# A graph network in one launch: index work moved out of the opening, and the decoder's stages split and reordered

### Which function is being tuned?

```python
def step(h, w):                                  # 5 GRU layers, 6250 nodes, 128 features
    m = h @ w
    agg = segment_sum(m[src], dst, n_nodes)      # 100000 edges
    gi, gh = agg @ gru_wih.T + gru_bih, h @ gru_whh.T + gru_bhh
    ...                                          # r, z, n
    return (1.0 - z) * n + z * h
h = relu(x @ enc_w1.T + enc_b1) @ enc_w2.T + enc_b2
...
out = sigmoid(relu(relu(h) @ dec_w1.T + dec_b1) @ dec_w2.T + dec_b2)
x = layernorm(x + out)
def layer(h, W, b):                              # twice, 128 -> 256 -> 128
    return relu((h + segment_sum(h[src], dst, n) / max(count, 1)) @ W + b)
x = layernorm(x + layer(layer(x, W1, b1), W2, b2))
```

### What was edited?

The two last chunks of each layer's gathers are left out (178 in place of 180). The fields of the chunks (`chunk_fields`), their transposition on TensorE and the copies to `idxT` and `dstT` move from the opening to chunks 1 and 3 of the first half, the first two one-hot tiles to chunks 5 and 6. `powers` and the first messages come one batch earlier in the opening, and the seven stores of their rows are issued from SP's queue. In layer 6's start the last strip's `hid` and `y` stand one chunk earlier. The decoder's `dec2` is split: the normalisation becomes `dec2n`, the split into parts with the store of the rows `x1r`. For strip 4 `dec2n` stands behind the sums of strip 6, and for strip 6 `dec2` stands in the chunk of `dec1`.

```diff
-FIELDS2, MIDS, POWERS, COLUMNS2, M0_AT, M0_LAG, M0_KEPT = 0, 1, 2, 2, 4, 2, 5
+MIDS, POWERS, M0_AT, M0_LAG = 2, 1, 3, 2
+FIELDS2, COLUMNS2 = (0, 1), (0, 3)
...
+CHUNKS = GT * NCH - 2
+CHUNK_ROWS = (TPS * NCH, CHUNKS - TPS * NCH)
...
-    "decode": {n: at(n - 1, sums=0, gates0=0, gates1=1, dec1=3, dec2=4, x1T=6) for n in range(1, 4)},
+    "decode": {n: at(n - 1, sums=0, gates0=0, gates1=1, dec1=3, dec2=4, dec2n=4, x1r=6, x1T=6) for n in range(1, 4)},
...
-PLANS["decode"].update({4: at(3, sums=0, gates0=0, gates1=1, dec1=2, dec2=2, x1T=4) + at(5, sums=4, gates0=5, gates1=6),
-                        5: at(4, sums=0) + at(5, dec1=0, dec2=1) + at(4, gates0=2, gates1=3) + at(5, x1T=4) + at(4, dec1=5, dec2=6),
-                        0: at(6, sums=0) + at(4, x1T=1) + at(6, gates0=1, gates1=2, dec1=3, dec2=4, x1T=6)})
+PLANS["decode"].update({4: at(3, sums=0, gates0=0, gates1=1, dec1=2, dec2=2, dec2n=2, x1r=4, x1T=4) + at(5, sums=4, gates0=5, gates1=6),
+                        5: at(4, sums=0) + at(5, dec1=0, dec2=1, dec2n=1) + at(4, gates0=2, gates1=3) + at(5, x1r=4, x1T=4) + at(4, dec1=5, dec2=6),
+                        0: at(6, sums=0) + at(4, dec2n=0, x1r=1, x1T=1) + at(6, gates0=1, gates1=2, dec1=3, dec2=3, dec2n=3, x1r=4, x1T=6)})
...
-                       5: at(4, sums=0, hid=1, y=3), 0: at(6, sums=0, hid=1, y=2)})
+                       5: at(4, sums=0, hid=1, y=3), 0: at(6, sums=0, hid=0, y=1)})
...
-    clock, begun, issued, used, plan = 0.0, 20.0 if layer == 0 else None, [], [], {}
+    clock, begun, issued, used, plan = 0.0, 24.0 if layer == 0 else None, [], [], {}
...
+            for t in range(STRIPS):
+                of = m_rows[0][:, t * TPS:(t + 1) * TPS, :, :].rearrange("p t h f -> p t (h f)")
+                to = rows_d[0][row_tiles(t), :].rearrange("(t p) x -> p t x", p=P)
+                sp.wait_ge(s["m0_lo"], t + 1)
+                sp.dma_start(to, of).then_inc(s["rows_out"], 16)
             half_store(0)
...
-                if n >= M0_AT + M0_KEPT:
-                    rows_store(n - M0_AT - M0_KEPT + 1, n - M0_AT - M0_KEPT, 0)
...
-            for t in range(BUILT[0] - M0_AT - M0_KEPT, STRIPS):
-                rows_store(t + 1, t, 0)
...
                 if stage == "dec2":
                     act.wait_ge(s["o_set"], i + 1)
                     act.activation(x1_s, x1_s, ACT.Sigmoid).then_inc(s["sig_set"], 1)
+                if stage == "dec2n":
                     deviation(i)
-                if stage == "x1T":
+                if stage == "x1r":
                     high(q, layer, strip, s["x1_set"], i + 1, x1_s, X1_SCALE)
...
                     if i < STRIPS - 1:
                         x_load(TURN[i + 1])
+                if stage == "x1T":
                     act.wait_ge(s["x1T_ps_set"], i + 1)
...
                     clear_rows()
+                if stage == "dec2n":
                     dve.wait_ge(s["sig_set"], i + 1)
...
-                if stage == "x1T":
+                if stage == "x1r":
                     low(q, layer, strip, x1_s, X1_SCALE)
...
-                    if u == 0 and c in (2, 4):
-                        edge_onehot(c // 2 - 1)
+                    if (u, c) == FIELDS2:
+                        chunk_fields()
                     if u == 0 and c == 3:
                         h_low(0)
+                    if (u, c) == COLUMNS2:
+                        dve.wait_ge(s["cols2_ps"], 1)
+                        dve.tensor_copy(idxT[:, 0:CHUNKS], banks[:, 6, 0:CHUNKS]).then_inc(s["idx_set"], 1)
+                        dve.wait_ge(s["idx_set"], 2)
+                        clear_rows()
+                    if u == 0 and c > 4:
+                        edge_onehot(c - 5)
...
-                    pe.wait_ge(s["idx_set"], 2)
                     pe.wait_ge(s["scales_set"], 1)
```

More of the change, by code:

```diff
@@ L150, in gather_plan @@
             chunks = []
-            while begun is not None and len(used) < GT * NCH:
+            while begun is not None and len(used) < CHUNKS:
                 i = len(used)
@@ L179, in tile_ends, with used_by @@
     before, after = due(layer, n, c)
-    return [i // NCH for i in before + after if i % NCH == NCH - 1]
+    return [i // NCH for i in before + after if i % NCH == NCH - 1 or i == CHUNKS - 1]
+def used_by(layer, j):
+    return layer * CHUNKS + min((j + 1) * NCH, CHUNKS)
 class Steps:
@@ L467, in tiles_kept @@
                     if 0 < to < 7:
-                        hot_load(to, tile, (layer * GT + j + 1) * NCH)
+                        hot_load(to, tile, used_by(layer, j))
+            for t in range(STRIPS):
[3 more added lines that the diff above has]
+                sp.dma_start(to, of).then_inc(s["rows_out"], 16)
             half_store(0)
@@ L524, in _ @@
             pool.wait_ge(s["pad_out"], 16)
-            for i, r in enumerate((TPS * NCH, (GT - TPS) * NCH)):
+            for i, r in enumerate(CHUNK_ROWS):
                 pool.indirect_dma_start(near2[0:r, i * P:(i + 1) * P], None, keys_d.rearrange("(a b) -> a b", b=1),
@@ L534, in gathers @@
                 pool.wait_ge(s["rows_out"], 16 * STRIPS * (layer + 1))
-                for i in range(GT * NCH):
-                    n = layer * GT * NCH + i
+                for i in range(CHUNKS):
+                    n = layer * CHUNKS + i
                     if n >= SLOTS and n % 2 == 0:
@@ L595, in rows_store @@
             def rows_store(count, strip, layer):
-                act.wait_ge(s["m0_lo"] if layer == 0 else s["lo_set"], count)
+                act.wait_ge(s["lo_set"], count)
                 of = m_rows[layer % 2][:, strip * TPS:(strip + 1) * TPS, :, :].rearrange("p t h f -> p t (h f)")
@@ L610, in _ @@
                     m0_high(n - M0_AT)
-                if n >= M0_AT + M0_KEPT:
-                    rows_store(n - M0_AT - M0_KEPT + 1, n - M0_AT - M0_KEPT, 0)
-                if n == COLUMNS2:
-                    act.wait_ge(s["cols2_ps"], 1)
-                    act.activation(dstT[:, :], banks[:, 7, 0:GT * NCH], ACT.Copy).then_inc(s["idx_set"], 1)
-            for t in range(BUILT[0] - M0_AT - M0_KEPT, STRIPS):
-                rows_store(t + 1, t, 0)
             def by(layer):
@@ L628, in tiles_out @@
                         continue
-                    act.wait_ge(s["edge_used"], (layer * GT + j + 1) * NCH)
+                    act.wait_ge(s["edge_used"], used_by(layer, j))
                     if 0 < layer < 6:
@@ L784, in _ @@
                                 evict(batch)
+                        if layer == 0 and (n, c) == COLUMNS2:
+                            act.wait_ge(s["cols2_ps"], 1)
+                            act.activation(dstT[:, 0:CHUNKS], banks[:, 7, 0:CHUNKS], ACT.Copy).then_inc(s["idx_set"], 1)
                     if layer == 4 and n == 0:
@@ L1021, in _ @@
                     m0_low(n - M0_AT - M0_LAG)
[L1022 to L1026, removed]
             def leading(u):
@@ L1034, in edge_onehot @@
                     dve.wait_ge(edge_hot_out[j % 2], 16 * (j // 2))
-                dve.tensor_tensor(edge_hot[:, j % 2, :].rearrange("p (k d) -> p k d", d=P),
-                                  dstT[:, j * NCH:(j + 1) * NCH].unsqueeze(2).broadcast_to((P, NCH, P)),
-                                  iota_h[:, :, 0].unsqueeze(1).broadcast_to((P, NCH, P)), ALU.is_equal).then_inc(s["edge_set"], 1)
+                m = min(NCH, CHUNKS - j * NCH)
+                dve.tensor_tensor(edge_hot[:, j % 2, 0:m * P].rearrange("p (k d) -> p k d", d=P),
+                                  dstT[:, j * NCH:j * NCH + m].unsqueeze(2).broadcast_to((P, m, P)),
+                                  iota_h[:, :, 0].unsqueeze(1).broadcast_to((P, m, P)), ALU.is_equal).then_inc(s["edge_set"], 1)
             def clear_rows():
@@ L1043, in _ @@
                 m0_low(t)
-            dve.wait_ge(s["m0_lo"], STRIPS)
-            clear_rows()
             counted = work[0:WROWS, 0, 0:PWIN * P // 2].bitcast(f16).rearrange("p (g j) -> p g j", j=P)
@@ L1444, in _ @@
                     m0(n - M0_AT)
[L1445 to L1452, removed]
             pe.wait_ge(s["parts_lo"], 2)
@@ L1544, in gathered @@
                 j, k = divmod(i, NCH)
-                use = layer * GT * NCH + i
+                use = layer * CHUNKS + i
                 slot = use % SLOTS
@@ L1558, in gathered @@
                 pe.matmul(edge_ps, edge_rows[:, slot, 0:F], marks, start=k == 0, stop=False, skip_group_check=True)
-                pe.matmul(edge_ps, edge_rows[:, slot, F:2 * F], marks, start=False, stop=k == NCH - 1, skip_group_check=True).then_inc(s["edge_used"], 1)
+                pe.matmul(edge_ps, edge_rows[:, slot, F:2 * F], marks, start=False, stop=k == NCH - 1 or i == CHUNKS - 1, skip_group_check=True).then_inc(s["edge_used"], 1)
             def gates(q, b):
@@ L1683, in _ @@
                             first_dense(n, c)
+                            if (n, c) == COLUMNS2:
+                                pe.wait_ge(s["bits2_set"], 2 * len(THIRDS) + 1)
```

(7 more changed lines are left out.)

### Where does the old version spend its time?

How to read it: one execution, slowest core, us unless ns; L and a number is a source line. 1 busy time by engine, 2 the same in 40 slices (tenths; PEclk the granted TensorE clock), 3 DMA queues, 4 the chain that set the end, 5 groups by cost and what they waited for, 6 DMA issues and landing times.

```text
span 2248.0 us, 33511 instructions
## 1 busy us (share of the span) xinstructions
PE 2115.8 (94%) x13610; PEld 1326.1 (59%) x13610; DVE 841.2 (37%) x1638; ACT 505.2 (22%) x639; POOL 1329.0 (59%) x1285
## 2 busy tenths in 40 slices
PE   5699999999999999999999999999989999799994
PEld 2566666666666566666666665666655555455552
DVE  6787877543334322233122332333442101102133
ACT  4455655411112111122111221222321001000000
POOL 2077775037776177770777716777303777647774
PEclk8799999999999999999999999999999999899997
DMA  4354455365555555545556455665545665667763
GB/s 131 109 161 143 135 172 153 94 218 177 173 184 135 179 187 180 188 126 175 181 184 191 137 175 164 201 187 164 147 151 173 217 218 168 199 206 237 247 203 75
DMA packets 208285, 384.70 MB, mean 171 GB/s; under 512 B 33071, under 2 KB 146093, under 8 KB 207998
## 3 DMA queue, kind: packets, MB, share of 16 engines
q1 hardware_dynamic: 103606, 250.13, 33.9%
q0 software_dynamic: 41040, 84.20, 14.2%
q10 hardware_dynamic: 63480, 48.15, 6.9%
HBM read 314.93 MB, written 67.44 MB: 170 GB/s over the span
## 4 chain that ended last, share of the span: by engine, by line
PE 79%; DVE 7%; POOL 5%; issue 3%; DMA 3%; ACT 1%; ACTq 0%; POOLq 0%; DVEq 0%
PE banks L1458 49%; PE banks L1481 7%; POOL scratch L539 5%; PE banks L1565 4%; PE banks L1566 4%; PE banks L1567 4%; PE banks L1558 3%; PE banks L1559 3%; PE banks L1425 2%; PE banks L1598 2%; DMA scratch<-m_rows,idxT 2%; DVE arena L959 1%; PE banks L1648 1%; PE banks L1641 1%; DVE scratch L1035 1%
## 5 line engine op out<-in xcount | busy, mean ns | idle before, releaser
L539 POOL DMA_INDIRECT scratch<-m_rows,idxT x1260 | 1311.7, 1041 | 857.9 <-issue 470.5
L1458 PE MATMUL banks<-ring,arena 128*128 128x448 fp8e3 (+1 forms) x3234 | 639.9, 356 | 8.0 <-DVE gate_in L1111 8.0
L1458 PE MATMUL banks<-ring,parts 128*128 128x448 fp8e3 (+1 forms) x3234 | 640.4, 356 | 2.4 <-ACT arena L740 2.1
L1458 PEld LDWEIGHTS banks<-ring,arena 128*128 128x128 f16 x3234 | 312.0, 98 | 303.0 <-issue 20.8
L1458 PEld LDWEIGHTS banks<-ring,parts 128*128 128x128 f16 x3234 | 312.3, 98 | 296.8 <-issue 14.9
L1481 PE MATMUL banks<-ring,parts 128*128 128x448 fp8e3 (+1 forms) x1078 | 234.3, 357 | 2.1 <-DVE parts L1011 2.1
L1558 PE MATMUL banks<-scratch 128*128 128x128 fp8e3 x1260 | 170.4, 221 | 33.5 <-DMA scratch<-m_rows,idxT 32.2
L593 ACT ACTIVATE ring<-banks 128x1000 int16<-128x1000 f32 x132 | 167.3, 1304 | 84.3 <-PE banks L1425 66.4
L1559 PE MATMUL banks<-scratch 128*128 128x128 fp8e3 x1260 | 170.5, 221 | 0.0
L638 ACT ACTIVATE arena<-banks,c_gate 128x448 f32<-128x448 f32 x70 | 44.3, 633 | 533.2 <-PE banks L1567 533.2
L1558 PEld LDWEIGHTS banks<-scratch 128*128 128x128 f16 x1260 | 123.1, 98 | 57.0 <-DMA scratch<-m_rows,idxT 36.9
(11 more groups left out here) (234 smaller groups left out, 1920.9 us busy)
## 6 DMA issues: line engine op xcount, KB each, us to landing
ring<-pair_counts SPq DMA_DIRECT2D x120, 896.0 KB, 4.7
ring<-pair_counts SPq DMA_DIRECT2D x90, 672.0 KB, 4.3
pair_counts<-ring SPq DMA_DIRECT2D x10, 2800.0 KB, 11.1
scratch<-m_rows,idxT POOLq DMA_INDIRECT x1260
scratch<-edge_hot SPq DMA_DIRECT2D x60, 288.0 KB, 5.2
m_rows<-parts ACTq DMA_DIRECT2D x28, 448.0 KB
ring<-pair_counts SPq DMA_DIRECT2D x24, 512.0 KB, 4.5
m_rows<-arena ACTq DMA_DIRECT2D x21, 448.0 KB
```

Source lines behind the costliest of these rows:

```text
L539: pool.indirect_dma_start(edge_rows[:, n % SLOTS, :], None, rows_d[layer % 2], bass.IndirectOffsetOnAxis(ap=idxT[:, i:i + 1], axis=0), bou ...
L1458: return pe.matmul(psA[:, b, 0:width], m_rows[layer % 2][:, t, part, :], pair[:, b * H:b * H + width, r], start=t == part == 0, stop=t == ...
```

### How fast was the old version?

| | |
|---|---|
| median of 3 runs | 2248.8 us (2248.38 to 2249.41) |
| the profiled execution | 2249.61 us, span 2248.0 us |
| busy: PE, DVE, ACT, POOL | 94%, 37%, 22%, 59% |
| granted clock of TensorE, 50 to 100 us; 1950 to 1970 us; 2160 to 2248 us | 0.69; 0.66; 0.83 |
| PE's waits for gathered rows, 460 to 1340 us; 1340 to 1600 us | 0.7 us; 5.2 us |
| the same, 1860 to 2000 us; 2000 to 2248 us | 9.9 us; 16.0 us |
| PE's waits for DVE's one-hot batches (L959), whole span; 126 to 460 us | 25.3 us; 9.8 us |

### What was expected?

TensorE's work bounds it through layer 4 after a VectorE-paced opening, then GpSimd's gathers in the last two layers; 5.5 + 1 + 11 + 3.5 + 2.6 = 23.6 us less gave 2225 us, range 2217 to 2235.

### Faster or slower?

The kernel now needs 1.0% less time.

The changed kernel took 2225.84 us (median of 4 runs, 2223.17 to 2228.39) against 2248.59 us: ratio 0.9898, 95% interval 0.9881 to 0.9916. The profiled execution has a span of 2223.2 us, 24.8 us less than before; runs of this kernel spread over 5 us; those of before over 1.4 us in these four, and over 9 us in eleven later ones.

The account below looks back on a forecast made before the run.

Parts of the forecast that it names:

- What bounds the two last layers: Layers 5 and 6: when the last strip's rows are stored and how many gathers follow, one per 1.30 us, count.
- Two gathers fewer: Each layer's gathers: 2.6 us less in each of layers 5 and 6, and 1 us by layer 4 from fewer matmuls.
- The opening: Before layer 0: first product about 5.5 us earlier, 3.08 us eviction wait gone, 3 us charged for VectorE; net 5.5 us.
- The 3 us charged for VectorE's moved work: Layer 0's first unit: chunk-field work moved from the opening falls among VectorE's batches, costing 3 us.
- The decoder: Ahead of layer 5: sums first save about 5 us, last strip's rows come 8.3 us earlier; with fewer gathers about 11.
- the wait for the Relu: Decoder, last strip's second product: it waits for the 1.00 us Relu, 1.2 us with handover.
- The start of layer 6: Hidden product ahead of an 8.85 us chunk but waiting 2.2 us, output product one 6.05 us chunk earlier: 3.5 us net.

### Why was the prediction right, and which terms were off?

The forecast was 2225 us, and the kernel took 2225.84 us. That it came so close is luck: the terms missed on both sides and cancelled. In the two traces the gain is 24.8 us, and it came up as follows.

| stretch | forecast, us | in the traces, us |
|---|---|---|
| up to strip 4's second decoder product | 6.5 | 5.4 |
| from there to the end of layer 5 | 11 | 9.9 |
| from there to strip 6's output product in layer 6 | 3.5 | 6.3 |
| from there to the end | 2.6 | 3.2 |

**What bounds the two last layers: right, and the main cause.** The forecast said that in layers 5 and 6, behind the decoder, the end follows when the last strip's rows are stored and how many gathers follow, since GpSimd issues them one per 1.30 us. That is the main cause of the gain: 5.4 us had come up by strip 4's second decoder product, and the other 19.4 us of the 24.8 came where these gathers set the pace. The traces show the first gather of layer 5 14.0 us earlier, the first of layer 6 21.6 us, the last one 23.4 us and the end 24.8 us. For layer 6 this is shown outright: from its first gather to the end of the span it took 257.7 to 258.4 us in the traces of all six kernels with 178 gathers, whatever else was changed in them, and 261.4 and 260.8 us in the kernel before and in the changed one with 180. Undoing the pieces that start the gathers earlier cost time: with strip 4's normalisation ahead of the sums again the kernel took 2230.83 us, 5.0 us more; with the products of layer 6's start one chunk later 2230.79 us, 5.0 more; with 180 chunks a layer instead of 178 it took 2235.37 us, 9.5 more; with the last strip's second decoder product one chunk later 2228.39 us, 2.6 more, which the spread of the runs does not separate from nothing. Work of TensorE that was moved within the row of gathers did not count: with the 4.57 us dense chunk put ahead of the last gathers of layer 5 the kernel took 2226.40 us, not less; the last rows then came 6.3 instead of 4.2 us behind their issue, and the next product took 4.83 instead of 3.27 us. That also refuted my own theory after the result, that this chunk cost 4 us. Layer 5 is less simple than layer 6: from its first gather to the first of layer 6, five kernels with 178 gathers and the same start of layer 6 took 262.5 to 266.8 us, as the pieces behind the last rows ran at either clock. The five undone pieces, the opening among them, add up to 26.3 us against 22.8 for the whole; whether they overlap or this is the spread of the runs is open.

**Two gathers fewer: the mechanism right, the size not settled.** The sum had 2.6 us in each of the two layers and 1 us in the others, 6.2 us; undone it cost 9.5 us, with single runs 5.4 to 15.4 us above the changed kernel. In layer 6 the size fits: from first gather to end 2.5 us more. In layer 5 the issues took 3.9 us more, and TensorE's pieces behind the last rows ran slower, which the forecast had not priced: the last chunk took 5.71 us and the next product 4.79 us, against 4.57 and 3.27 us. As they took 5.89 and 4.88 us in a kernel with 178 chunks too, this is not the two chunks' cost alone.

**The opening: too large.** Charged with 5.5 us, it is worth 3 to 4: undone it cost 4.2 us, and the last strip's output product in layer 0 comes 2.7 us earlier. The first dense product started only 3.6 us earlier, not 5.5. VectorE, for which it had waited, was done 4.0 us earlier (89.41 against 93.38 us), about the 4.4 us of the moved chunk fields, so no gain from the first messages one batch earlier shows; and ScalarE's last eviction of the opening came 0.4 us behind VectorE. The first gates were 7.0 us ahead, as the 3.08 us wait behind the stores went too. Then TensorE waited more: for VectorE 4.9 instead of 2.2 us from 94 to 173 us, and for VectorE and ScalarE 11.5 instead of 9.8 us from 173 to 430 us. The 3 us charged for VectorE's moved work were too few.

**The decoder: the size right, by luck in part.** The forecast had the last strip's rows 8.3 us earlier: 5 us of the wait ahead of layer 5, and 3.3 us for moving the strip's second product ahead of a dense chunk. Counted from strip 4's second product, the first gather came 8.6 us earlier. TensorE's 8.0 us wait fell to 3.0, as forecast, and strip 6's gates started 4.9 us earlier. But they now stood behind a wait of 3.66 us, since ScalarE copies strip 4's transposed rows behind two loads of `x` (2.1 us of issue), and they took 5.3 us instead of 3.8:

```profile
1661.00:1665.00 4.00, 3.93 (x12) 3.57 (x13) 0.00 (x0) 1.11 (x1) 0.00 (x0) 0.60 0.65 192
```

```profile
1671.30:1675.00 3.70, 3.69 (x18) 3.28 (x18) 0.00 (x0) 1.06 (x1) 0.00 (x0) 1.00 0.29 120
```

The first line is the changed kernel, the second the one before: the granted clock was 0.60 in the first and 1.00 in the second (columns: stretch, length, busy us of PE, PEld, DVE, ACT and POOL, granted clock, DMA share, GB/s). From the gates' end to the second product it took 3.2 us less, the 3.3 us charged; the wait for the Relu was 1.15 us (1.2 in the forecast). So the product came 4.9 - 1.5 + 3.2 = 6.6 us earlier. The 2.1 us that bring this to 8.6 were foreseen by nobody: from the issue of the store of the last strip's rows to the first gather it took 7.8 us before (1708.72 to 1716.51 us) and 5.7 us after (1696.83 to 1702.52 us). In the traces of the six variants of the changed kernel it took 5.5 to 6.0 us. Why is open. With the product put back alone, the first gather came 2.1 us later and the kernel took 2.6 us more.

**The start of layer 6: too small.** The sum had 3.5 us, from one dense chunk of 6.05 us less and a wait of 2.2 us more, which makes 3.85 and not 3.5. With the products put back alone the output product came 5.5 us later, 3.7 of them by the move, and the kernel took 5.0 us more. Between the two kernels it was 6.3 us, counted from the end of layer 5: the chunk that left the path was the first of layer 6, and before it took 8.7 us from its start to the next piece's (1959.68 to 1968.37 us), not 6.05. The forecast priced it at the length of a chunk at the full clock. First the kernel before, then the changed one:

```profile
1960.00:1964.00 4.00, 4.00 (x12) 1.62 (x11) 1.80 (x3) 0.00 (x0) 0.00 (x0) 0.50 0.16 56
1964.00:1968.00 4.00, 4.00 (x20) 1.92 (x19) 0.00 (x0) 0.00 (x0) 0.00 (x0) 0.87 0.00 0
```

```profile
1950.00:1956.00 6.00, 6.00 (x34) 3.26 (x33) 0.00 (x0) 1.86 (x2) 0.00 (x0) 1.00 0.00 0
```

Before, the granted clock was 0.50 from 1960 to 1964 us and 0.87 from there to 1968, behind waits for rows of up to 4.3 us; after, it was 1.00 and the chunk took 6.22 us. 1.00 is the level of 2.4 GHz, 0.50 that of 1.2 GHz, and 0.87 a mixture. The Trainium skill, "TensorE: Matmul & The Clock Gate", Part 1, says that an idle array drops to 1.2 GHz and a busy one goes back to 2.4 GHz; the trace of before agrees, with 0.50 behind its waits and 1.00 from 1968 us on. Part of the low clock only moved: in the changed kernel layer 5's last dense chunk stands right behind the last rows and took 4.57 us, where the one before took 3.19 us.

### What carries over to other kernels?

Where one engine issues a long row of gathers, price a change by when the row starts, how many are in it and what comes between its end and the next start; moving TensorE's work about inside the row was worth nothing here (2226.40 against 2225.84 us). A wait for rows should be charged with the matmuls behind it at the low clock, not only with its own length: a chunk took up to 2.9 us more here (9.12 against 6.21 us). When a wait is removed, look for the next thing that was ready only because of it: here, behind a wait that fell by 5 us, one for a copy behind two DMA issues grew from 1.2 to 3.7 us.

### What did the runs show of the hardware that was not expected?

- The time from the issue of layer 5's last gather to the use of its rows was 4.2 us in the changed kernel, with the DMA engines busy for 0.90 of the 8 us around that issue. It was 6.3 and 7.2 us in the two kernels in which the last dense chunk stood ahead of the gathers, with shares of 1.03 and 1.02, which is full. At shares of 0.60, 0.76, 0.77 and 0.80 it was 4.6, 4.2, 4.3 and 4.8 us, so up to 0.90 the share says little. The Trainium skill, "DMA: Bandwidth & Descriptors", SWDGE vs HWDGE vs iDMA, says that each DMA engine takes in turn from the internal queues that software and hardware feed; that the loads delayed the gathers in this way fits, and no run isolates it.
- The 32 matmuls of layer 5's first chunk took 6.21 us in the changed kernel and 9.12 us in the one with the last strip's product put back, behind the same 2.96 us wait: the low clock falls on different pieces from one execution to the next. Where the chunk took 9.12 us, the next wait, for ScalarE's copy, was 1.21 instead of 3.66 us, and the gates behind it started 19.6 instead of 19.2 us behind strip 4's second product. A slow chunk can so hide in a wait, and the length of a wait in one trace is not what it costs.
- Traces of kernels that are the same up to there differed by up to 2.2 us at layer 0's last output product and by 3.8 us soon behind. Single traces were therefore compared from a common landmark on.
